# FFN tiles of a vision block: the third of three fp16 casts of the inner activations, VectorE to ScalarE

## What was changed

The cast of blocks 4 and 5 of each tile becomes an activation (Copy) on ScalarE, put behind the tile's six Gelus, with a semaphore of its own. VectorE skips its cast for these two blocks, waits for that semaphore and does the subtraction as before.

```diff
@@ stage_c, VectorE @@
             def split_h(i, s, b):
 
-                dve.wait_ge(gel_done, NB * i + b + 2)
-                wait(dve, y_done, i - 1)
-                dve.tensor_copy(gh[:, s, b:b + 2, :], gel[:, b:b + 2, :]).then_inc(gh_done, 1)
-                dve.wait_ge(gh_done, NB // 2 * i + b // 2 + 1)
+                if b == NB - 2:
+                    dve.wait_ge(gh_act, i + 1)
+                else:
+                    dve.wait_ge(gel_done, NB * i + b + 2)
+                    wait(dve, y_done, i - 1)
+                    dve.tensor_copy(gh[:, s, b:b + 2, :], gel[:, b:b + 2, :]).then_inc(gh_done, 1)
+                    dve.wait_ge(gh_done, 2 * i + b // 2 + 1)
                 dve.tensor_tensor(gl[:, s, b:b + 2, :], gel[:, b:b + 2, :], gh[:, s, b:b + 2, :],
                                   ALU.subtract).then_inc(gs_done, 1)
@@ stage_c, ScalarE, end of a tile @@
+                high_h(i, r % 2, NB - 2)
+
+            def high_h(i, s, b):
+                act.wait_ge(gel_done, NB * i + b + 2)
+                wait(act, y_done, i - 1)
+                act.activation(gh[:, s, b:b + 2, :], gel[:, b:b + 2, :], ACT.Copy).then_inc(gh_act, 1)
```

More of the change, by code:

```diff
@@ L725, in stage_c @@
         ready = [sem(f"dest_ready{w}") for w in range(2)]
+        gh_act = sem("gh_act")
         oh_ready, cnt_ready, stats_ready = sem("oh_ready"), sem("cnt_ready"), sem("stats_ready")
```

## The program it belongs to

```python
gate_logits = jnp.einsum('bte,en->btn', x, Wg) + bg
top = jnp.argmax(gate_logits, axis=-1)
h = jax.nn.gelu(jnp.einsum('bte,neh->nbth', x, W1) + b1[:, None, None, :], approximate=False)
y = jnp.einsum('nbth,nhe->nbte', h, W2) + b2[:, None, None, :]
onehot = jax.nn.one_hot(top, N_EXP, dtype=x.dtype)
out = jnp.einsum('nbte,btn->bte', y, onehot)
...
h = h + _L0_ffn_ref(_layernorm(h, axis=-1), ...)
```

## Baseline

| quantity | before |
|---|---|
| median of 3 runs | 1610.1 us (1609.14 to 1610.15) |
| the profiled execution | 1608.8 us |
| its span | 1607.0 us |
| TensorE matmul busy | 1399.0 us (87%) |
| VectorE busy | 1120.1 us (70%) |
| ScalarE busy | 850.9 us (53%) |
| GpSimd busy | 758.6 us (47%) |
| mean granted TensorE clock | 0.937 |

### Its profile

One profiled execution on the slowest core, in us unless ns is written; L12 is line 12 of the kernel. 1 busy time (PEld: TensorE's weight loads), 2 busy tenths in 40 slices (PEclk: granted clock), 3 DMA queues, 4 the chain that ended last, 5 costly groups with the idle time before them and its releaser, 6 DMA issues.

```text
span 1607.0 us, 48057 instructions
## 1 busy us (share of the span) xinstructions
PE 1399.0 (87%) x14109; PEld 1302.8 (81%) x14110; DVE 1120.1 (70%) x2115; ACT 850.9 (53%) x1583; POOL 758.6 (47%) x888
## 2 busy tenths in 40 slices
PE   5899999999969996537549888888999999999997
PEld 5899999999969996425438877777889899898987
DVE  3687777777775566897747665655677777777775
ACT  4575555555533331637536555555556566565664
POOL 1111222222225541327768888888655555455454
PEclk9999999999989998556769999999999999999999
DMA  8557464464314444002242222222211111111121
GB/s 278 216 204 293 141 228 179 140 228 180 137 42 131 131 129 143 3 13 78 79 148 87 90 88 90 87 90 83 74 59 52 56 56 57 57 52 59 48 64 32
DMA packets 80265, 176.81 MB, mean 110 GB/s; under 512 B 11994, under 2 KB 61080, under 8 KB 79582
## 3 DMA queue, kind: packets, MB, share of 16 engines
q1 hardware_dynamic: 55218, 124.38, 23.5%
q0 software_dynamic: 20224, 40.72, 7.2%
q10 hardware_dynamic: 4780, 11.20, 2.1%
HBM read 130.06 MB, written 47.47 MB: 110 GB/s over the span
## 4 chain that ended last, share of the span: by engine, by line
PE 28%; POOL 11%; issue 10%; DMA 5%; DVE 4%; ACT 1%; POOLq 1%; DVEq 1%; ACTq 0%
PE cps L1106 14%; PE cps L1121 12%; POOL rows L756 7%; DMA out<-H 5%; POOL out L1192 2%; DVE bn L807 2%; POOL H L1183 1%; PE cps L1096 1%; PE cps L1097 1%; DVEq L807 1%; POOL H L1182 0%; DVE hTl L863 0%; ACT H L1010 0%; DVE H L954 0%; POOLq L745 0%
## 5 line engine op out<-in xcount | busy, mean ns | idle before, releaser
L1106 PE MATMUL cps<-H,w1s 128*128 128x256 f16 x3150 | 450.0, 274 | 9.1 <-ACT H L1024 4.7
L1121 PE MATMUL cps<-w2s,H 128*128 x3780 | 418.8, 247 | 41.2 <-DVE H L945 30.6
L1024 ACT ACTIVATE H<-cps,b1s 128x256 f32<-128x256 f32 x630 | 297.9, 473 | 274.0 <-PE cps L1106 246.2
L1121 PEld LDWEIGHTS cps<-w2s,H 128*128 128x128 f16 x3780 | 325.5, 98 | 75.0 <-issue 58.1
L1106 PEld LDWEIGHTS cps<-H,w1s 128*128 x3150 | 300.0, 98 | 40.0 <-issue 14.9
L274 PE MATMUL acc<-wp,xh 128*128 128x192 f16 x1176 | 291.5, 248 | 9.9 <-DVE xl L356 9.8
L276 PE MATMUL acc<-wp,xh 128*128 128x192 f16 x1176 | 291.0, 247 | 0.0
L277 PE MATMUL acc<-wp,xl 128*128 128x192 f16 x1176 | 291.0, 247 | 0.0
L1192 POOL DMA_INDIRECT out<-H x210 | 224.8, 1070 | 140.0 <-issue 139.4
L952 DVE CAST H<-H 128x512 f16<-128x512 f32 x315 | 146.7, 466 | 160.1 <-ACT H L1024 155.2
L424 POOL COPY H<-xr 128x384 f32<-128x384 f32 x168 | 85.5, 509 | 363.6 <-PE tp L261 348.1
(11 more groups left out here) (152 smaller groups left out, 2062.9 us busy)
## 6 DMA issues: line engine op xcount, KB each, us to landing
xr<-x SPq DMA_DIRECT2D x84, 896.0 KB, 4.6
H<-rows SPq DMA_DIRECT2D x105, 196.0 KB
skew<-kpad SPq DMA_DIRECT2D x48, 394.0 KB, 3.4
wsplit<-H ACTq DMA_DIRECT2D x1, 5376.0 KB, 14.9
out<-H POOLq DMA_INDIRECT x210
rows<-H,dest POOLq DMA_INDIRECT x197, 2.4
w1s<-wsplit SPq DMA_DIRECT2D x2, 1536.0 KB, 9.5
H<-w ACTq DMA_DIRECT2D x1, 2304.0 KB, 42.5
```

The source lines that it names most:

```text
L1024: act.activation(gel[:, b, :], ps[:, bank, 0:TS], ACT.Gelu, bias=b1s[:, bass.ds(NB * ex + b, 1)], scale=1 / WSCALE).then_inc(gel_done, 1)
L1106: mm = pe.matmul(o, w1s[:, h, bass.ds(ex * HID + part * W1F + b * P, P)], mov, start=(n == 0), stop=(n == 4))
L1121: mm = pe.matmul(o, g[:, s, b, t], w2s[:, h, bass.ds(ex * (NB * D) + b * D, D)], start=(b == 0 and j == 0 and n == 0), stop=(b == NB - 1 a ...
```

## Timing with the edit

Slower: a run takes 0.62% more time than it did.

The change makes the kernel slower: 1619.99 us (median of 5, 1617.22 to 1622.66) against 1609.65 us (median of 5, 1608.63 to 1610.15), a ratio of 1.0062 with a 95% interval of 1.0047 to 1.0077, some 10 us. The profiled execution has a span of 1618.2 us, 11.2 more than before.

What follows compares the result with a forecast made beforehand. GpSimd was taken to set the pace in the first regime and TensorE to be busiest in the second, neither bound by VectorE or ScalarE. Cheaper scatters gave 1610.1 - 1 = 1609 us, range 1605 to 1613.

Steps and rivals of the forecast that it cites:

- the delay of 0.2 us: At the end of each FFN tile: VectorE's subtraction ends perhaps 0.2 us later, because ScalarE's copy is slower.
- the matmuls that read it come four pairs of matmul groups later, about 4 us: On TensorE after a tile's last subtraction: its readers come about 4 us later, against a subtraction perhaps 0.2 us late.
- nothing lies on TensorE's path: FFN tiles: of the 45 us of casts taken from VectorE over 105 tiles, none is on TensorE's path.
- The term with the wrong sign: GpSimd's scatters in the first regime: a tenth of 11 us comes from this cast, so 1 us is gained.
- ScalarE's gaps: Between a tile's last Gelu and the next tile's first: waits for TensorE take up a start some 0.25 us later.
- The way to the other side: 65 tiles bound by TensorE: ScalarE's copy of turned tokens comes 0.25 us late, 16 us, 1626 us; chance of slower 0.13.

## Afterwards

### Why the prediction was wrong

The prediction was no change, 1609 us within 1605 to 1613; measured were 1619.99 us, a ratio of 1.0062 (1.0047 to 1.0077).

**The main cause.** ScalarE's copy of 128x512 takes 0.63 us where VectorE's cast took 0.43, so the subtraction that needs it, which VectorE runs next in order, starts 0.20 us later in each tile (1.15 and not 0.95 us after the last Gelu's start). Of the 11.2 us between the two profiled executions, 6.6 lie in the tiles that GpSimd holds and 3.8 in the last 62. The delay costs by where it puts the subtraction beside GpSimd's instructions, and it does so twice. In the first 40 tiles, where GpSimd sets the pace, a scatter that GpSimd issues shortly after the subtraction's start is held until the subtraction ends, and that is now 0.24 us later for it: 1.40 and not 1.16 us. The scatters make 4.1 of the 4.2 us by which a stretch of 31 tiles grew. In the last 62, TensorE sets the pace, in a loop of four tiles. There it is the subtraction that is held, by GpSimd's residual addition: it then takes 1.2 to 1.5 us and not 0.69. The split of the next tile's tokens stands behind it on VectorE and ends too late for TensorE. In the kernel before the subtraction was held ahead of 5 of 14 loop ends, in the changed one ahead of 12, and 12 of 14 loop ends instead of 6 show a standstill of TensorE of 0.42 us: 2.5 us in 400 us, of the 3.8 us that the 62 tiles lost.

**The step that failed.** The prediction saw the delay of 0.2 us and its size was right. It then said that "the matmuls that read it come four pairs of matmul groups later, about 4 us", and that nothing lies on TensorE's path. That looks at the readers of the subtraction's result alone. It left out the GpSimd instructions beside the subtraction, which it holds up or which hold it up, and the work that stands behind it in VectorE's queue. With the split of the next tokens moved ahead of the next cast and subtraction in the changed kernel, ScalarE's work and the late start kept, that standstill was gone from all 14 loop ends, the 62 tiles took 421.7 us instead of 435.6, and the kernel took 1595.09 us.

**The term with the wrong sign.** The prediction let GpSimd's scatters become 1 us cheaper in all, as VectorE does less beside them; in the stretch of 31 tiles they became 4.1 us dearer. A saving of that size did come: of 26 scatters of 1.02 to 1.10 us 2 remain, 1.6 us less. What the term left out is the subtraction, which stayed and moved: 19 scatters held to 1.15 or 1.16 us gave way to 21 of 1.39 to 1.43 us, 5.6 us more. With the subtraction delayed by another 0.23 us, to 1.38 us, it starts after the scatter has begun, nearly all scatters are back at 0.97 to 0.99 us, and the kernel took 1611.52 us, with more work than the changed one. With ScalarE copying block 5 alone and the start at 1.02 us, the scatter took 1.28 us, and the kernel 1609.86 us. So the cost follows the overlap and not the delay as such.

The Trainium skill, "SBUF — State Buffer", section "Who interferes with whom", states that a VectorE instruction with two SBUF inputs contends with a GpSimd instruction that reads SBUF, and that "Issue order, not op shape, decides who blocks." The traces agree in two cases: a subtraction of 0.69 us that starts 0.39, 0.27 or 0.15 us ahead of a scatter makes it 1.16, 1.28 or 1.40 us long, ending each time 0.86 us after the subtraction's own end; and beside GpSimd's residual addition, in the kernel before and the changed one, a subtraction that starts second ends 0.55 us after the addition, while in the kernel where ScalarE copies block 5 alone the addition started 0.06 us after the subtraction, and it was the addition that took 1.50 us instead of 0.99. With the scatter first they do not agree: a subtraction that starts 0.06 to 0.13 us after it leaves both undisturbed (0.98 or 0.99 and 0.69 us), and at 0.25 to 0.28 us it is the scatter, though first, that takes 1.07 to 1.10 us.

**What was right.** ScalarE's gaps took up its work: with the same copy added to the kernel before, into a tile that nobody reads, it took 1610.09 us, a ratio of 1.0002 (0.9993 to 1.0012). The copy was put at 0.60 us and takes 0.63. The way to the other side that the prediction named, a late copy of the turned tokens on ScalarE, did not come about: that copy still waits 0.35 us for TensorE.

**What stays open.** Why TensorE stands still at the loop end is argued and not shown. It reads the tile's expert number there, and the argument is that its sequencer, which reads instructions ahead of the matmuls, had lost its head start in the wait for the split. In all seven traces the standstills of over 0.3 us ahead of the loop's first matmuls stand where the matmuls that need the split started within 0.30 us of its end, and none where they started 0.36 us or more after it; but no run took away the read of the expert number itself. Why the residual addition falls just ahead of the late subtraction at nearly every loop end was not taken apart. The early split was not run without the change, and its 1595.09 us lie some 15 us below the kernel before, so they do not price the change by themselves. About 2.3 us of the first part's loss lie in the last two tiles of it, where the pace passes from GpSimd to TensorE, and were not taken apart.

### What to carry to other kernels

When a step goes to an idle engine that does it more slowly, ask not only who reads its result but what stands behind its reader in that engine's queue, and what a third engine does at that moment. A start that is 0.2 us later can fall on the worst place beside another engine's instruction, and a further 0.2 us can bring most of the time back; so look at the offsets between the two engines' instructions in the timeline, not at their busy shares. And where an engine runs several tasks in order, try the one that the bottleneck waits for first: here the split of the next tokens put first took 25 us off the changed kernel, 13.9 of them where TensorE sets the pace and waits for it, and the rest in the first part, where the scatters fell elsewhere.

### What the runs showed of the hardware

The hold between VectorE's subtraction (two inputs in SBUF) and GpSimd's scatter depends on their offset by hundredths of a microsecond. With the subtraction 0.15 us ahead the scatter took 1.40 us; with it 0.02 us ahead the scatter took 0.98 and the subtraction 0.74; with it 0.06 us behind, 0.99 and 0.69; with it 0.27 us behind, 1.08 and 0.69. GpSimd's residual addition (0.99 us), started 0.03 us ahead of the subtraction, made it 1.51 us long; started 0.06 us after a subtraction of 0.69 us, the addition itself took 1.50 us. Two casts back to back on VectorE, 128x16 and 128x512, overlapped: the second started 0.09 us after the first, which took 0.18 us.
